# Softmax maxima carried as extra contraction rows of the stacked q, written by ScalarE

### What is the reference?

```python
for i in range(DEPTH):                       # 4
    y = layernorm(h, ln1_w[i], ln1_b[i])
    qkv = (y @ qkv_w[i] + qkv_b[i]).reshape(B, NTOK, 3, HEADS, hd)   # 64, 197, 3, 8, 16
    q, k, v = qkv.transpose(2, 0, 3, 1, 4)
    attn = softmax(einsum('bhnd,bhmd->bhnm', q, k) * scale)
    o = einsum('bhnm,bhmd->bhnd', attn, v)
    h = h + (o.transpose(0, 2, 1, 3).reshape(B, NTOK, DIM) @ proj_w[i] + proj_b[i])
    y = gelu(layernorm(h, ln2_w[i], ln2_b[i]) @ fc1_w[i] + fc1_b[i])
    h = h + (y @ fc2_w[i] + fc2_b[i])
```

### What does the change do?

The 12 parts of the maxima go into rows 96 to 127 of `stack` (12 used, the rest zero): the transposition writes PSUM partitions 96 to 127, ScalarE copies them for the four heads of the group into the q half of `stack`, and the k half holds a constant 0/1 pattern there, set once by GpSimd. "keys" is then one matmul of 128 rows instead of one of 96 and one of 128; "scores" still reads 96 rows. VectorE's cast is gone. In the order, "mrow" moves ahead of the second half of "keys" in each step, and ahead of the last "keys" of the unit before.

```diff
@@ -276,7 +276,6 @@
         negmax = carve(2, 2, HG)
         negres = carve(2, 2, HG)
         mparts = carve(2, 2, 32, dt=BF16)
-        mrows = carve(2, NT + 1, dt=BF16)
         sq, y = carve(T2), carve(T2)
         rowm2 = carve(5)
         qk32 = carve(2, T2)
...
@@ -296,7 +295,6 @@
         wproj_next, wfc2_next = carve(2, D), carve(2, D)
         vecs = carve(8)
         bias = carve(8)
-        msel = carve(HG, P, dt=BF16)
         L1W, L1B, L2W, L2B, PB, F2B, F1B = 0, 1, 2, 3, 4, 5, 6
         QB, KB, VB, HB, OB, FB = 0, 1, 2, 3, 5, 6
         Q_TERMS = (0, 0, 0, 1, 1, 2)
...
@@ -355,10 +353,10 @@
                 yield "p_var", 1, 0, 0
             if cur:
                 yield "scores", 0, 1, 0
+            if cur:
+                yield "mrow", 0, 0, 0
             if tail:
                 yield "keys", -1, 3, 1
-            if cur:
-                yield "mrow", 0, 0, 0
             if tail:
                 yield "norm", -1, 2, 0
             for i in range(3):
...
@@ -383,8 +381,8 @@
                 if i == 2 and prep:
                     yield "scores", 1, 0, 0
                 if cur:
+                    yield "mrow", 0, i + 1, 0
                     yield "keys", 0, i, 1
-                    yield "mrow", 0, i + 1, 0
                 if i > 0 and cur:
                     yield "norm", 0, i - 1, 0
                 if i == 0 and tail:
...
@@ -460,7 +458,7 @@
                 for par in range(2):
                     for g in range(2):
                         sp.sem_inc(s_stacked[par][g], 16 * NLD)
-                sp.wait_ge(s_zero, 5)
+                sp.wait_ge(s_zero, 4)
                 load_prep(0)
                 load_tail(0)
 
...
@@ -504,13 +502,15 @@
             def _(pool):
                 credit(pool, "p_hi p_res p_mid p_lo")
                 pool.memset(vaug, 1.0).then_inc(s_ones, 1)
-                pool.memset(msel, 0.0).then_inc(s_sel, 1)
-                pool.wait_ge(s_sel, 1)
+                pool.wait_ge(s_ones, 1)
+                pool.memset(stack[KROWS:P].rearrange("p a h s n -> p (a h s n)"), 0.0).then_inc(s_sel, 1)
                 for part in range(3):
-                    pool.affine_select(out=msel, in_=msel, compare_op=ALU.not_equal, fill=1.0,
-                                       base=-HG * part, pattern=[[-1, HG], [0, P]],
-                                       channel_multiplier=1).then_inc(s_sel, 1)
-                    pool.wait_ge(s_sel, part + 2)
+                    for b in range(2):
+                        for g in range(2):
+                            pool.wait_ge(s_sel, 4 * part + 2 * b + g + 1)
+                            sel = stack[KROWS:P, b, HG * g:HG * g + HG, 1]
+                            pool.affine_select(out=sel, in_=sel, compare_op=ALU.not_equal, fill=1.0, base=-HG * part,
+                                               pattern=[[-1, HG], [0, T2]], channel_multiplier=1).then_inc(s_sel, 1)
 
                 def split(u):
 
...
@@ -541,9 +541,9 @@
             def _(pe):
                 credit(pe, "p_vared p_qk_mm p_v_mm t_projected t_vared t_fc1 t_fc2 "
                            "a_scores a_mT a_keys a_pv")
-                pe.wait_ge(s_sel, 4)
+                pe.wait_ge(s_sel, 13)
                 pe.wait_ge(s_ones, 1)
-                pe.wait_ge(s_zero, 5)
+                pe.wait_ge(s_zero, 4)
 
                 def fold_prep(L, u):
 
...
@@ -636,7 +636,7 @@
                         done(pe, "a_lo", u, i)
                         done(pe, "a_mrows", u, i - 1)
                         for tt in range(2):
-                            last = pe.matmul(ps[0:32, 7, tt * P:tt * P + KT[tt]], mparts[0:KT[tt], ap, tt, :],
+                            last = pe.matmul(ps[KROWS:P, 7, tt * P:tt * P + KT[tt]], mparts[0:KT[tt], ap, tt, :],
                                              identb[0:KT[tt], 0:KT[tt]], start=True, stop=True)
                         last.then_inc(sems["a_mT"], 1)
                     elif name == "keys":
...
@@ -645,9 +645,8 @@
                         done(pe, "a_exp", u, 2 * i + t - 1)
                         for hh in range(HG):
                             o = ps[0:KT[t], 2 + hh // 2, (hh % 2) * NT:(hh % 2 + 1) * NT]
-                            pe.matmul(o, ks[:, HG * g + hh, b * NT + t * P:b * NT + t * P + KT[t]],
-                                      qs[:, HG * g + hh, b * NT:(b + 1) * NT], start=True, stop=False)
-                            last = pe.matmul(o, msel[:, hh, 0:KT[t]], mrows[:, ap, 0:NT], start=False, stop=True)
+                            last = pe.matmul(o, stack[:, par, HG * g + hh, 1, b * NT + t * P:b * NT + t * P + KT[t]],
+                                             stack[:, par, HG * g + hh, 0, b * NT:(b + 1) * NT], start=True, stop=True)
                         last.then_inc(sems["a_keys"], 1)
                     elif name == "values":
                         done(pe, "a_exp", u, 2 * i + 1)
...
@@ -679,7 +678,7 @@
             @block.scalar
             def _(sc):
                 credit(sc, "p_squared p_logged p_rstd p_qk_out t_squared t_logged t_rstd t_gelu "
-                           "a_exp a_logsum a_rsum")
+                           "a_mrows a_exp a_logsum a_rsum")
 
                 def fold_prep(L, u):
                     exp_ln_tables()
...
@@ -720,7 +719,15 @@
                         sc.activation(act[:, 1, :], ps[:, 6, 0:T2], ACT.Gelu, bias=bias[:, HB + 1:HB + 2]).then_inc(sems["t_gelu"], 1)
 
                 def attend(name, u, i, t):
+                    par = u[1]
+                    b, g = divmod(i, 2)
                     ap = i % 2
+                    if name == "mrow":
+                        done(sc, "a_mT", u, i)
+                        done(sc, "a_keys", shift(u, -2), 7)
+                        sc.activation(stack[KROWS:P, par, HG * g:HG * g + HG, 0, b * NT:(b + 1) * NT],
+                                      ps[KROWS:P, 7, 0:NT].rearrange("p (a n) -> p a n", a=1).broadcast_to((P - KROWS, HG, NT)),
+                                      ACT.Copy).then_inc(sems["a_mrows"], 1)
                     if name == "keys":
                         done(sc, "a_keys", u, 2 * i + t)
                         done(sc, "a_pv", u, i - 2)
...
@@ -754,8 +761,8 @@
 
             @block.vector
             def _(dve):
-                credit(dve, "p_normed p_v_out t_added t_normed t_done a_max a_hi a_res a_mid a_lo a_mrows a_sums a_out")
-                for z in (negmax, mparts, mrows):
+                credit(dve, "p_normed p_v_out t_added t_normed t_done a_max a_hi a_res a_mid a_lo a_sums a_out")
+                for z in (negmax, mparts):
                     dve.memset(z, 0.0).then_inc(s_zero, 1)
                 dve.memset(wproj_next, 0.0).then_inc(s_zero, 1)
                 dve.memset(bqkv_row, 0.0).then_inc(s_zero, 1)
...
@@ -832,10 +839,6 @@
                         dve.tensor_copy(mp[:, :, HG:2 * HG], negres[:, ap]).then_inc(sems["a_mid"], 1)
                         done(dve, "a_mid", u, i)
                         dve.tensor_tensor(mp[:, :, 2 * HG:3 * HG], negres[:, ap], mp[:, :, HG:2 * HG], ALU.subtract).then_inc(sems["a_lo"], 1)
-                    elif name == "mrow":
-                        done(dve, "a_mT", u, i)
-                        done(dve, "a_keys", u, 2 * (i - 2) + 1)
-                        dve.tensor_copy(mrows[0:32, ap, 0:NT], ps[0:32, 7, 0:NT]).then_inc(sems["a_mrows"], 1)
                     elif name == "values":
                         done(dve, "a_pv", u, i)
                         done(dve, "a_logsum", u, i - 2)
```

### What did one profiled run look like?

How to read it: one execution, slowest core, us unless ns; L and a number is a source line. 1 busy time by engine, 2 the same in 40 slices (tenths; PEclk the granted TensorE clock), 3 DMA queues, 4 the chain that set the end, 5 groups by cost and what they waited for, 6 DMA issues and landing times. The chain is left out here.

```text
span 6484.6 us, 101048 instructions
## 1 busy us (share of the span) xinstructions
PE 4991.9 (77%) x30082; PEld 2824.9 (44%) x30082; DVE 4759.5 (73%) x8618; ACT 3670.3 (57%) x5729; POOL 2283.8 (35%) x1375
## 2 busy tenths in 40 slices
PE   8978888878888788888888885777677767777666
PEld 2335555555555555555555551333333333333332
DVE  2037777667777677776776764989999999999997
ACT  4546666656666566665666663555555555555554
POOL 0011111111111111111111114666666666666665
PEclk9889999999999999999999996888888888888888
DMA  9953333323333333333333321332332223323332
GB/s 106 109 60 48 46 45 45 46 42 45 45 46 47 46 45 45 45 45 46 45 45 45 45 38 56 103 103 97 102 100 100 97 97 101 105 97 100 107 103 86
DMA packets 355010, 449.16 MB, mean 69 GB/s; under 512 B 45079, under 2 KB 288704, under 8 KB 354848
## 3 DMA queue, kind: packets, MB, share of 16 engines
q1 hardware_dynamic: 354848, 447.41, 36.2%
HBM read 282.94 MB, written 9.38 MB: 45 GB/s over the span
## 5 line engine op out<-in xcount | busy, mean ns | idle before, releaser
L1136 POOL TENSOR_TENSOR arena<-arena 128x916 f32<-128x916 f32 x512 | 1126.2, 2203 | 761.9 <-DVE arena L1470 584.7
L1374 ACT ACTIVATE ps<-arena 128x456 f32<-128x456 f32 x1024 | 650.1, 641 | 1085.1 <-DVE arena L1470 1083.7
L727 ACT ACTIVATE arena<-ps 128x788 f32<-128x788 f32 (+1 forms) x1024 | 843.0, 823 | 681.6 <-PE ps L650 680.9
L1470 DVE TENSOR_TENSOR_SCAN arena<-ps,arena 128x458 f32<-128x458 f32 x1024 | 1077.8, 1093 | 84.4 <-issue 40.9
L823 DVE TENSOR_REDUCE arena<-ps 128x4 f32<-128x788 f32 (+1 forms) x1024 | 991.8, 969 | 193.9 <-PE ps L631 193.4
L524 POOL TENSOR_SCALAR arena<-arena 128x788 bf16<-128x788 f32 x128 | 109.3, 854 | 2769.6 <-ACT arena L715 2769.6
L650 PE MATMUL ps<-arena 128*128 128x197 bf16 (+1 forms) x4096 | 800.4, 250 | 1.9 <-issue 1.9
L648 PE MATMUL ps<-arena 96*128 96x197 bf16 (+1 forms) x4096 | 798.8, 250 | 0.9 <-ACT arena L727 0.8
L1248 PE MATMUL ps<-arena 128*128 128x458 bf16 x1024 | 297.6, 373 | 427.0 <-DVE arena L1478 427.0
L1478 DVE TENSOR_TENSOR arena<-arena,ps 128x916 f32<-128x916 f32 x512 | 555.6, 1085 | 53.2 <-PE ps L1248 52.3
L631 PE MATMUL ps<-arena 96*128 96x197 bf16 (+1 forms) x4096 | 530.3, 252 | 81.5 <-DVE arena L823 62.5
(11 more groups left out here) (195 smaller groups left out, 8955.4 us busy)
## 6 DMA issues: line engine op xcount, KB each, us to landing
arena<-brows SPq DMA_DIRECT2D x512, 458.0 KB, 3.8
arena<-arena SPq DMA_DIRECT2D x1536, 98.5 KB, 4.2
arena<-in_x SPq DMA_DIRECT2D x192, 196.0 KB, 19.5
out<-arena SPq DMA_DIRECT2D x32, 128.0 KB
out<-arena SPq DMA_DIRECT2D x32, 101.0 KB
brows<-arena SPq DMA_DIRECT2D x32, 57.2 KB, 1.8
arena<-in_txt SPq DMA_DIRECT2D x32, 32.0 KB, 3.3
arena<-in_L_tok_qkv_w SPq DMA_DIRECT2D x4, 192.0 KB
```

Of the source, the lines that this page charges most:

```text
L727: sc.activation(probs[0:KT[t], ap, t].rearrange("p (a b) n -> p a (b n)", a=2), ps[0:KT[t], 2:4, 0:2 * NT], ACT.Exp).then_inc(sems["a_exp" ...
L1136: pool.tensor_tensor(flat(inp[:, n % 2]), flat(du[:, par]), flat(brep[:, n % RING]), ALU.mult).then_inc(sems["m_inp"], 1)
L1374: sc.activation(images(ps[:, k, 0:S2])[:, :, 1:S], images(delta[:, par, k])[:, :, 1:S], ACT.Exp, scale=amat[:, n:n + 1]).then_inc(sems["m_ ...
L1470: dve.tensor_tensor_scan(state[:, n % 2, k], ps[:, k, 0:S2], inp[:, n % 2, k], 0.0, ALU.mult, ALU.add).then_inc(sems["m_scan"], 1)
```

### How long did it take before?

| | |
|---|---|
| time, median of 3 | 6484.45 us (6475.12 to 6489.14) |
| profiled execution | 6486.4 us, span 6484.6 us |
| PE busy | 4991.9 us, 77% of the span |
| VectorE (DVE) busy | 4759.5 us, 73% |
| ScalarE (ACT) busy | 3670.3 us, 57% |
| GpSimd (POOL) busy | 2283.8 us, 35% |
| stretch 1300 to 2100 us (layers): PE, DVE, ACT, POOL busy | 652.10, 555.70, 491.07, 146.13 us |
| granted TensorE clock in that stretch | 0.98 |

### What did the forecast say?

The prediction took in-order queues between TensorE, VectorE and ScalarE to bound the layers, no engine being full. 0.7 + 0.8 = 1.5 us a round, 128 x 1.5 = 192 us, slightly less for end rounds, gave 6655 us, range 6430 to 6765.

### What happened to the run time?

Slower: a run takes 5.4% more time than it did.

The changed kernel takes 6833.27 us (6829.09 to 6848.1, 4 runs) against 6485.14 us on the same chip: 348 us more, ratio 1.0543, 95% interval 1.0524 to 1.0563. That is outside the forecast range, which ended at 6765 us.

The account below looks back on a forecast made before the run.

Parts of the forecast that it names:

- The chain through ScalarE: Transformer layers: exponential waits for transposition and copy, 0.7 us left; copy before the GELU, 0.8 us; 1.5 us more per round.
- The dropped matmuls: Second matmul of each keys pair: 2.8 us of TensorE a round, 358 us if all lay on the path.
- its rival: Copies fall into ScalarE's idle time, half the saved matmuls lies on the path: 180 us go, 6305 us; faster 0.2.
- VectorE's four casts: VectorE in each round: loses four casts of 0.34 us, with no value in the sum.

### Why the direction was right and the size wrong

The main cause: the change lengthens the chain of waits through ScalarE, by its copies and by the new order, which costs 232 of the 348 us, and it lowers TensorE's granted clock, which costs the other 116 us. Shown by the changed kernel with 24 matmuls per round whose results nobody reads: the granted clock in the layers went from 0.88 to 0.91 back to 0.98 to 1.00, and the time from 6833.27 to 6708.15 us, against 6476.42 us for the kernel before on that chip. The 232 us hold what the dropped matmuls gain at that clock, and also what the 24 unread ones cost, so 116 us is the least that the clock took.

**The chain through ScalarE: right mechanism, undersized.** The prediction added two terms per round. In the step in which GpSimd splits q and k, the exponential waits for transposition and copy, so that ScalarE's logarithm (which it calls the normalisation) comes 1.4 us later, of which 0.7 us would be left; and one copy of 0.82 us stands ahead of the GELU. That made 1.5 us. The copy took 0.825 us. At full clock the logarithm came 1.38 us later against the split; how much of that is left two steps on was not measured. The MLP's second matmul waited 111.0 us for the GELU over 118 rounds, 0.94 us a round, where it had waited 1.2 us in all; with the new order alone it had stood idle for 3.6 us, so this wait comes with the copy. The whole round grew by 232 / 128 = 1.81 us. VectorE's wait for the reciprocal, which the prediction named but priced in no other step, rose in the layers from 93.6 us (134 waits) to 526.3 us (471 waits, four a round) at full clock.

With TensorE kept busy, the copy in the old order cost 251 us and the new order without the copy 152 us. Putting the changed kernel back into the old order gave nothing (6839.79 us): there the copy stands ahead of the logarithm and the reciprocal, and VectorE waited 490.8 us for the reciprocal, while the keys waited 21.1 us for the copy. That the copy costs only because it takes longer than the cast that it replaces (0.825 against 0.343 us) and so delays the keys does not fit these waits; no run lengthened the cast on VectorE to test it by itself.

**The dropped matmuls: wrong sign.** The prediction counted 358 us of TensorE time gone and let a part of it offset the rest; its rival let half of it be gained. Dropped alone, with every wait, cast and order as before, they made the kernel slower: 6614.15 against 6475.12 us, with the granted clock at 0.90. In one round, after a wait of 1.83 us for VectorE, four groups of matmuls that the drop did not touch took 2.6 us more, at the lower of the two levels (a matmul of 197 columns every 0.17 us instead of 0.09; 197 columns in 0.17 us is about 1.2 GHz). The projection of the values behind that wait was slow, 1.4 us or more, in 42 of 121 rounds, against 4 of 124 in the kernel before, where the wait was 1.25 us, with twice the keys ahead of it. Sixteen unread matmuls in that wait brought the kernel with the drop to 6410.79 us: at 0.97 the drop is worth 66 us.

The Trainium skill, page "TensorE: Matmul & The Clock Gate", section "What's actually happening", puts it as "the default state is throttled, and activity releases the throttle". The runs agree: the granted clock went down (0.98 to 0.90) when matmuls were taken away and up (0.90 to 0.97, 0.88 to 0.98) when unread ones were added.

**The step that failed** was to count the removed matmuls only as work taken off TensorE, at the pitch that they had at the clock before, and to leave the granted clock out. In its place the runs showed a clock that fell with them: 139 us slower with the drop alone, and 116 us or more of the changed kernel's loss. That is most of the 178 us between forecast (6655) and time; the rest is the chain, 232 us where the forecast had 171 (6655 - 6484). The range of 6430 to 6765 us held the time at full clock, 6708 us, but not the time measured.

**VectorE's four casts** of 0.34 us, 176 us in 128 rounds, were given no value in the sum. No run took them away alone, so what they are worth is open. VectorE's busy time between 1300 and 2100 us fell from 555.70 to 479.80 us (fewer casts, and fewer rounds in the same time) while the kernel got slower.

### What carries over to other kernels?

Work that looks redundant on a waiting TensorE may be what holds its clock: before taking matmuls out, look at the idle stretches around them and at what runs right behind, and test with unread matmuls in the stretch. Moving a short operation from one engine to another is priced by what stands behind it in the new queue, not by busy shares: ScalarE had 43% of the span free, and four copies of 0.82 us a round in place of VectorE's casts still cost 251 us, with the old order and TensorE kept busy. An order of instructions that puts a late operand's consumer first holds everything behind it on that engine: the new order alone cost 152 us at full clock.

### What did the runs show of the hardware?

- Dropping 4,096 matmuls alone made the kernel 2.2% slower (139 us); with 2,048 unread ones added (16 in each of 128 rounds) it was 1.1% faster than before (66 us). The granted clock moved from 0.98 to 0.90 to 0.97 in the layers.
- In the step in which GpSimd splits q and k, a wait of 1.25 us (before) left TensorE at full speed in 120 of 124 rounds. Waits of 1.83, 1.95 and 2.19 us (drop alone, order alone, the change) were followed by matmuls at half speed, but not in every round: in 42 of 121 with the drop alone and in 72 of 114 with the change. The median wait ahead of slow and of fast rounds was 1.72 and 1.84 us with the drop alone and 2.19 and 2.18 us with the change, so the length of this wait alone does not decide.
- A VectorE cast of 128 x 8 elements took 1.44 to 1.55 us beside a GpSimd operation on 128 x 788 elements that took 1.59 to 1.70 us, 0.82 us beside one of 0.85 us, and 0.17 us elsewhere in the round. The Trainium skill, page "SBUF — State Buffer", section "Who interferes with whom", says that only the port pair that VectorE and GpSimd share contends, and that it is an exclusive lock. The trace agrees in that the 1.55 us cast in the kernel before ends with GpSimd's 1.70 us operation, within 0.03 us.
- ScalarE's copy onto 32 partitions (788 columns, PSUM to bf16) took 0.825 us, the exponential of as many columns on 128 partitions 0.818.
